# Low parts in two portions, gate chunks one step sooner, and the gate's variance summed on ScalarE

### Which function is being tuned?

```python
x = x + conv(layernorm_channels(x))              # 7 x 7 kernels computed per pixel
t = to_tokens(x)                                 # 50176 tokens of 64 channels
n = (t - mean(t)) / sqrt(var(t) + 1e-5)          # the gate's and the experts' input
logits = n @ Wg + bg
top_w, top_i = top_k(logits, 2); top_w = softmax(top_w)
t = t + sum over the 2 chosen e of top_w[e] * (gelu(n @ W1[e] + b1[e]) @ W2[e] + b2[e])
```

### What was edited?

The low part of the maps is computed in two column halves, the first after unit 3 and the second after unit 5; what waits for it counts two signals a step. A gate chunk is loaded one step earlier in the load queue. The square of a chunk becomes seven activations, each of which also gives the sum of its 64 columns, and VectorE's reduction goes.

```diff
@@ -708,7 +708,7 @@
 
 
     XN = D * P8 * WP
-    XR, PR, BR, XC, SQ, RR = 8, 6, 3, 3, 2, 3
+    XR, PR, BR, XC, RR = 8, 6, 3, 3, 3
     GS = len(STRIP_SETS[0])
     tab = tables
 
@@ -733,7 +733,7 @@
         u_ps = ctx.enter_context(nc.psum_tensor("u_ps", [P, 512], F32))
 
         xc = [sb(f"gate_xc{i}", [P, CHUNK]) for i in range(XC)]
-        sq = [sb(f"gate_sq{i}", [P, GROUP, C]) for i in range(SQ)]
+        sq = sb("gate_sq", [P, GROUP, C])
         eps_t = sb("gate_eps_t", [P, 1])
         raw = [sb(f"gate_raw{i}", [P, BATCH, GROUP, E]) for i in range(2)]
         var = [sb(f"gate_var{i}", [P, BATCH, GROUP]) for i in range(2)]
@@ -808,7 +808,6 @@
         cen_out = sem("gate_cen_out")
         raw_out = sem("gate_raw_out")
         squared = sem("gate_squared")
-        var_done = sem("gate_var_done")
         std_done = sem("gate_std_done")
         own = sem("gate_own")
         gap_done = sem("gate_gap_done")
@@ -872,7 +871,7 @@
                 if n >= XR:
                     was, kind = divmod(n - XR, GS)
                     if kind == 0:
-                        sp.wait_ge(x_lo, was + 1)
+                        sp.wait_ge(x_lo, 2 * (was + 1))
                     else:
                         sp.wait_ge(z_done, NU * was + LAST_UNIT[kind] + 1)
                 par, g, top = quarter_of(t)[1], t % G, IN0[r]
@@ -931,8 +930,8 @@
                     load_step(t + 1)
                 if 0 <= t - 2 < STEPS:
                     store(t - 2)
-                if t in chunk_at:
-                    load_chunk(chunk_at[t])
+                if t + 1 in chunk_at:
+                    load_chunk(chunk_at[t + 1])
             sp.wait_ge(table_done, 1)
             sp.dma_start(tile_table[:, :].rearrange("(j p) c -> p j c", p=P),
                          table_i[:, :, :]).then_inc(table_out, 16)
@@ -1009,12 +1008,14 @@
                 if k == 0 and b >= 2:
                     act.wait_ge(own, (b - 2) * BATCH_OPS + 2)
                 nc.scalar.activation(raw[b % 2][:, k, :, :], now[:, :, C:C + E], ACT.Copy).then_inc(raw_out, 1)
-                if n >= SQ:
-                    act.wait_ge(var_done, n - SQ + 1)
-                nc.scalar.activation(sq[n % SQ][:, :, :], now[:, :, 0:C], ACT.Square, scale=0.125).then_inc(squared, 1)
+                if k == 0 and b >= 2:
+                    act.wait_ge(std_done, b - 1)
+                for j in range(GROUP):
+                    nc.scalar.activation(sq[:, j, :], now[:, j, 0:C], ACT.Square, scale=0.125,
+                                         accum_out=var[b % 2][:, k, j:j + 1]).then_inc(squared, 1)
 
             def deviation(b):
-                act.wait_ge(var_done, BATCH * (b + 1))
+                act.wait_ge(squared, GROUP * BATCH * (b + 1))
                 if b >= 1:
                     act.wait_ge(own, (b - 1) * BATCH_OPS + 1)
                 nc.scalar.activation(std[:, :], var[b % 2][:, :, :].rearrange("p n j -> p (n j)"),
@@ -1061,7 +1062,7 @@
                 r, n = strip_of(t, i), GS * t + i
                 if u == 0:
                     pe.wait_ge(b_lo, t + 1)
-                    pe.wait_ge(x_lo, t + 1)
+                    pe.wait_ge(x_lo, 2 * (t + 1))
                 elif u == LAST_UNIT[0] + 1 or u == LAST_UNIT[1] + 1:
                     pe.wait_ge(x_in[n % XR], raw_uses(n % XR, n))
                 if NU * t + u >= 3:
@@ -1103,7 +1104,7 @@
                 seen = sum(2 * 16 * len(pieces(m)) for m in range(n + 1) if m % XC == n % XC)
                 pe.wait_ge(xc_in[n % XC], seen)
                 if n >= 1:
-                    pe.wait_ge(squared, n)
+                    pe.wait_ge(squared, GROUP * n)
                 placed_by_now = [b for t, b in place_at.items() if t < step_of(n)]
                 if placed_by_now:
                     pe.wait_ge(own, max(placed_by_now) * BATCH_OPS + 27)
@@ -1115,7 +1116,7 @@
 
             def counts(b):
                 pe.wait_ge(scanned, 2 * (b + 1))
-                pe.wait_ge(squared, 1 + max(n for n in range(CHUNKS) if step_of(n) <= placing_step(b)))
+                pe.wait_ge(squared, GROUP * (1 + max(n for n in range(CHUNKS) if step_of(n) <= placing_step(b))))
                 last = upto[:, :, BB - 1]
                 nc.tensor.matmul(u_ps[:, 0:DUOS], tab.before_p[:, :], last, start=True, stop=True)
                 nc.tensor.matmul(u_ps[:, 64:64 + DUOS], tab.every_p[:, :], last, start=True,
@@ -1144,16 +1145,21 @@
 
         @block.vector
         def _(dve):
-            def low_parts(t):
-                slot = GS * t % XR
+            def low_band(t):
                 dve.wait_ge(b_hi, t + 1)
                 if t >= 2:
                     dve.wait_ge(z_done, NU * (t - 2) + LAST_UNIT[0] + 1)
                 nc.vector.tensor_tensor(band_lo[t % 2][:, :], band[t % BR][:, :],
                                         band_hi[t % 2][:, :].bitcast(F32), ALU.subtract).then_inc(b_lo, 1)
+
+            def low_maps(t, part):
+                slot = GS * t % XR
+                cols = slice(XN // 2 * part, XN // 2 * (part + 1))
                 dve.wait_ge(x_hi, t + 1)
-                nc.vector.tensor_tensor(xq_lo[t % 2][:, :], xq[slot][:, :],
-                                        xq_hi[t % 2][:, :].bitcast(F32), ALU.subtract).then_inc(x_lo, 1)
+                if t >= 2:
+                    dve.wait_ge(z_done, NU * (t - 2) + LAST_UNIT[0] + 1)
+                nc.vector.tensor_tensor(xq_lo[t % 2][:, cols], xq[slot][:, cols],
+                                        xq_hi[t % 2][:, cols].bitcast(F32), ALU.subtract).then_inc(x_lo, 1)
 
             def weigh(t, u):
                 i, ((m, q), (m1, _)) = UNITS_OF[quarter_of(t)[0]][u]
@@ -1167,11 +1173,6 @@
                                         z_ps[(NU * t + u) % 3][0:MF, :, 0:CN].rearrange("p m (d x) -> p m d x", d=D),
                                         by.unsqueeze(2).broadcast_to([MF, 2, D, 2 * W]),
                                         ALU.mult).then_inc(weighted, 1)
-
-            def variance(n):
-                dve.wait_ge(squared, n + 1)
-                nc.vector.tensor_reduce(var[n // BATCH % 2][:, n % BATCH, :], sq[n % SQ][:, :, :], AX_X,
-                                        ALU.add).then_inc(var_done, 1)
 
             def wide(stat, n=E):
                 return stat[:, :].unsqueeze(2).broadcast_to([P, BB, n])
@@ -1291,7 +1292,9 @@
             dve.wait_ge(wg_done, 1)
             nc.vector.tensor_copy(tab.gate_rhs[:, C:C + E], u_ps[:, 0:E]).then_inc(rhs_ready, 1)
             dve.wait_ge(set_up, RR + 3)
-            low_parts(0)
+            low_band(0)
+            low_maps(0, 0)
+            low_maps(0, 1)
             for t in range(LAST):
                 if t in R_NEED:
                     dve.wait_ge(r_ready, max(part for part in range(len(R_PARTS)) if R_NEED[part] == t) + 1)
@@ -1303,15 +1306,16 @@
                     if u == 1 and t in place_at:
                         scan(place_at[t])
                     if u == 3 and t + 1 < STEPS:
-                        low_parts(t + 1)
+                        low_band(t + 1)
+                        low_maps(t + 1, 0)
+                    if u == 5 and t + 1 < STEPS:
+                        low_maps(t + 1, 1)
                     if u == 4 and t in rank_at:
                         first_choice(rank_at[t])
                     if u == 4 and t in place_at:
                         fill_rows(place_at[t])
                     if u == 5 and t in rank_at:
                         second_choice(rank_at[t])
-                    if u == 6 and t in chunk_at:
-                        variance(chunk_at[t])
                     if u == 7 and t in rank_at:
                         number_duo(rank_at[t])
                     if u == 7 and t in place_at:
```

### What did one profiled run look like?

How to read it: one execution, slowest core, us unless ns; L and a number is a source line. 1 busy time by engine, 2 the same in 40 slices (tenths; PEclk the granted TensorE clock), 3 DMA queues, 4 the chain that set the end, 5 groups by cost and what they waited for, 6 DMA issues and landing times. The chain is left out here.

```text
span 2595.8 us, 34530 instructions
## 1 busy us (share of the span) xinstructions
PE 2024.0 (78%) x10208; PEld 1239.5 (48%) x10208; DVE 1503.0 (58%) x2687; ACT 850.8 (33%) x1540; POOL 956.7 (37%) x1011
## 2 busy tenths in 40 slices
PE   8949889898889998899988321577877787877765
PEld 5735444454444554445544321455555554555544
DVE  4536566567778678787978444244444444444434
ACT  4521112122222222223222221355554554545530
POOL 6110000004242242441443566255555555555540
PEclk9969999999999999999989555788898988888975
DMA  9877777777776777777774221667666666676539
GB/s 288 179 157 186 192 177 178 197 189 198 189 194 170 205 200 185 203 200 190 214 191 107 67 61 47 192 195 202 190 197 198 189 194 191 190 203 191 159 109 343
DMA packets 284719, 474.18 MB, mean 183 GB/s; under 512 B 116145, under 2 KB 188388, under 8 KB 261566
## 3 DMA queue, kind: packets, MB, share of 16 engines
q1 hardware_dynamic: 247965, 423.23, 60.7%
q0 software_dynamic: 30528, 34.27, 4.7%
q10 hardware_dynamic: 6048, 14.57, 1.5%
HBM read 392.67 MB, written 81.93 MB: 183 GB/s over the span
## 5 line engine op out<-in xcount | busy, mean ns | idle before, releaser
L967 POOL DMA_INDIRECT token_rows<-gate_rows,gate_index x392 | 412.7, 1053 | 1022.1 <-DVE gate_index L1286 909.3
L1166 DVE TENSOR_TENSOR prod<-z_ps,r_all 119x896 f32<-119x896 f32 x512 | 544.5, 1084 | 202.2 <-PE z_ps L1079 112.1
L1498 POOL DMA_INDIRECT mixed<-exp_mix,exp_xt x474 | 481.2, 1015 | 417.9 <-DVE exp_mix L1636 270.4
L1083 PE MATMUL z_ps<-xq,band 112*119 112x448 f32 x1024 | 444.7, 569 | 46.2 <-DVE prod L1166 42.0
L1565 PE MATMUL exp_h_ps<-exp_tok,exp_pack 128*128 128x384 f32 x1264 | 301.3, 387 | 152.5 <-DVE exp_tok L1615 135.2
L1521 ACT ACTIVATE exp_hid<-exp_h_ps,exp_pack 128x384 f32<-128x384 f32 x632 | 343.4, 578 | 136.7 <-remote 73.3
L1565 PEld LDWEIGHTS exp_h_ps<-exp_tok,exp_pack 128*128 128x128 f32 x1264 | 243.2, 211 | 253.7 <-DVE exp_tok L1615 170.1
L1615 DVE CAST exp_tok<-exp_x_ps 128x384 fp32r<-128x384 f32 x158 | 88.0, 557 | 405.1 <-remote 244.9
L1083 PEld LDWEIGHTS z_ps<-xq,band 112*119 112x119 f32 x1024 | 183.6, 189 | 260.1 <-issue 189.7
L1096 PE MATMUL o_ps<-prod,pick 119*32 119x448 f32 x2048 | 246.1, 574 | 26.6 <-issue 19.5
L1577 PE MATMUL exp_y_ps<-exp_hid,exp_pack 128*64 128x384 f32 x1264 | 256.8, 530 | 0.0
(11 more groups left out here) (205 smaller groups left out, 2146.9 us busy)
## 6 DMA issues: line engine op xcount, KB each, us to landing
xq<-xs SPq DMA_DIRECT2D x192, 896.0 KB
exp_pack<-packs SPq DMA_DIRECT2D x316, 321.5 KB
exp_xt<-token_rows SPq DMA_DIRECT2D x158, 120.0 KB
xs<-xpad SPq DMA_DIRECT2D x32, 448.0 KB, 5.8
xin<-in_x_dram SPq DMA_DIRECT2D x8, 1568.0 KB, 11.3
co<-ob SPq DMA_DIRECT2D x512, 24.5 KB
merge_yt<-mixed ACTq DMA_DIRECT2D x28, 448.0 KB, 5.7
mixed<-exp_mix,exp_xt POOLq DMA_INDIRECT x474
```

Source lines behind the costliest of these rows:

```text
L967: pool.indirect_dma_start(out=token_rows[:, :], out_offset=bass.IndirectOffsetOnAxis(ap=index[b % RR][:, j:j + 1], axis=0), in_=rows[b % R ...
L1083: mm = nc.tensor.matmul(zt, band[t % BR][rows_in, at:at + MF], maps, start=True, stop=True)
L1166: nc.vector.tensor_tensor(prod[(NU * t + u) % PR][:, :, :].rearrange("p m (d x) -> p m d x", d=D), z_ps[(NU * t + u) % 3][0:MF, :, 0:CN].r ...
L1498: pool.indirect_dma_start(out=mixed[:, :], out_offset=bass.IndirectOffsetOnAxis(ap=xt[t % XT][:, j, ROW_ID:ROW_ID + 1].bitcast(U32), axis= ...
```

### How fast was the old version?

| what | value |
|---|---|
| time, median of 3 (lowest to highest) | 2604.15 us (2598.9 to 2623.92) |
| time of the profiled execution | 2597.57 us |
| its span in the profile | 2595.8 us |
| mean granted TensorE clock | 0.871 |
| TensorE (matmul) busy, whole span | 2024.0 us, 78% |
| VectorE busy | 1503.0 us, 58% |
| ScalarE busy | 850.8 us, 33% |
| 450 to 1380 us (930 us): TensorE busy | 831.6 us |
| 450 to 1380 us: VectorE busy | 707.8 us |
| 450 to 1380 us: ScalarE busy | 225.5 us |

### Faster or slower?

Change in run time: +2.3%.

The changed kernel takes 2664.6 us (median of 10 runs, 2654.15 to 2677.1) against 2597.3 us before (median of 10, 2591.09 to 2625.54) on the same chip: a ratio of 1.0234, with a 95% interval of 1.019 to 1.0278. It is slower; whether by more than 2% the interval leaves open. The profiled execution took 2668.7 us, 71.1 us more than the one before, at the same granted clock (0.873 against 0.871).

What follows compares the result with a forecast made beforehand. The prediction took VectorE and TensorE to run nearly abreast in the convolution-and-gate stage. Chunk 25, variance 13 and split 6, less 7 for the squares, made 37 us saved: 2567 us, range 2530 to 2608.

Steps and rivals of the forecast that it cites:

- strongest way to the other side: VectorE's wait for the deviation swallows the chunk's gain; squares lengthen the last 14 chunks by 28 us: 2626 us.
- splitting the 2.28 us subtraction in two lets products in between and should return 6 us: Convolution-and-gate stage: halving VectorE's subtraction returns about a third of TensorE's 17.7 us accumulator wait, 6 us.
- two main waits: TensorE, 450 to 1380 us: 35.3 us for a gate chunk's transfer, 17.7 us for VectorE to free an accumulator.
- The 35.3 us of waiting for the chunk are gone.: Convolution-and-gate stage: loading the gate chunk one step sooner removes TensorE's whole 35.3 us wait for its transfer.
- 25 of them return: Of the 35.3 us, 0.7 counted as saved, 25 us, since VectorE waits for ScalarE's deviation in ranking steps anyway.
- Waiting for a quarter's last stores one step earlier costs a few microseconds on the load queue, which has slack.: Load queue: the earlier wait for a quarter's last stores costs a few microseconds, with no term in the sum.
- The variance taken off VectorE returns 13 us in the placing steps.: Token-placing steps under convolution: VectorE loses 0.61 us a chunk over 21 chunks, saving 13 us.
- The squares cost 7 us in the last 14 chunks.: After the convolution: ScalarE's seven squares add about 1 us a chunk, up to 14 us, half counted, 7 us.

### Why was the prediction wrong?

The forecast was 2567 us, 37 us below the 2604.15 us it started from. The measured time is 2664.6 us, 67 us above the 2597.3 us of the runs of before beside it, and 39 us above the 2626 us that the prediction gave for its strongest way to the other side.

The main cause is the step "splitting the 2.28 us subtraction in two lets products in between and should return 6 us". With that split alone undone, the ratio to the kernel before falls from 1.0234 to 1.0013: the two portions cost 2.2% of the time, about 57 us of 2574, which is all of the loss but what lies within the interval of 1.0013 (0.998 to 1.0046). The halves do not cost it by their own length (two halves of 1.22 us against one of 2.28) nor by their place: with the halves right behind each other the ratio was still 1.0179. They cost it through GpSimd, which the prediction did not look at. In the ranking steps GpSimd issues 14 scatters, one every 1.27 us, about 18 us in a row. In this stretch TensorE's signals that an accumulator is ready come late (one of them 8.6 us behind the recorded end of its matmuls), and VectorE stands free beside complete accumulators, up to 9.9 us at a time. Before the change this took 69.5 us in the steps with the gate. One scatter in a run used to fall behind the subtraction and was held by it, up to 3.08 us in place of 0.97, which broke the run; behind a half it takes 2.00 us at most. With the halves this idle time was 140.6 us, 71 us more, where the steps with the gate took 65 us longer.

The trace of the kernel before had the sign of it: between 450 and 1380 us TensorE stood 19.5 us ahead of the sums of products with nothing named, which is more than the 17.7 us that the prediction called one of its two main waits, and VectorE waited 42.5 us for signals whose sender was not named. The prediction gave neither a term.

Three runs show this link to the scatters. With the two portions kept and the scatters spaced out by VectorE's products, the idle time beside complete accumulators was 0.0 us and the ratio 0.9984 (0.9955 to 1.0013). With the scatters spaced and the subtraction whole, the ratio was 0.9977, so that the portions cost nothing measurable there. With a single pause put into each run of scatters, the ratio was 1.0005 and that idle time 72.9 us, back at its level of before. The idle time is a measure of the loss only roughly: without it altogether the kernel was no faster than before, as other waits took its place, and with the chunk loaded late it was 121 us at the full loss (ratio 1.0234). Why TensorE's signals are late during a run of scatters stays open: nothing in the program makes TensorE wait directly for GpSimd, and ScalarE and VectorE wait only for scatters of three batches earlier. That a pause of about 2 us is enough was not isolated, since the one put in was mostly longer (3.49 us in the median); what speaks for it is that in the trace of before the nine runs of scatters with the longest hold-up have 2.3 us of this idle time on average and the other ten 4.9 us.

The other steps:

- "The 35.3 us of waiting for the chunk are gone." This held: no such wait is left in the profile. "25 of them return" did not. With the chunk put back to its late place the ratio stayed 1.0234 (1.0193 to 1.0276). In the kernel with the whole subtraction, VectorE waited before the reciprocal of the deviation 74.5 us (40.9 for ScalarE's deviation and 33.6 with nothing named) against 55.2 before the change, 19.3 us more. ScalarE reaches the deviation only behind the next maps' high part, 1.90 us, and a table load, 1.28 us, in the timeline. So the first half of the way to the other side that the prediction named, the wait for the deviation swallowing the chunk's gain, is borne out for about half of the 35.3 us; it makes no loss by itself. The rest is not traced in full, but the next point bears on it.
- "Waiting for a quarter's last stores one step earlier costs a few microseconds on the load queue, which has slack." The queue stood for them 33.8 us in the kernel with the whole subtraction, 11.3 us at each of three quarter ends, against 3.3 us in all before. ScalarE's wait for the maps, which come by the same queue, grew from 14.0 to 41.2 us, and with the chunk loaded late it was 13.6 us. This term was too small on the queue; what it cost of the kernel's time was not isolated.
- "The variance taken off VectorE returns 13 us in the placing steps." VectorE's busy time fell by 20 us, but the time did not show it: with the variance back on VectorE, and one square a chunk again, the ratio was 1.0200 (1.0149 to 1.0251) against 1.0234: beside the loss no gain can be seen. Without the loss, in the kernel with the whole subtraction, it cannot be seen either (1.0013). The likeliest reading, not isolated, is that the work taken off VectorE became wait for TensorE and ScalarE.
- "The squares cost 7 us in the last 14 chunks." They took 1.5 us a chunk against 0.55, as the lower bound had it, and the stretch behind the convolution grew by 7.8 us; with the squares undone it was back, at 153.7 us against 156.4. This term was of the right size.

So without the portions' cost the sum would not have held either: the earlier chunk and the squares on ScalarE together came to no change, 1.0013.

### What carries over to other kernels?

Before an instruction is split or moved, look at what runs beside it on the engines that share nothing with it in the program: a long VectorE operation can be the pause that keeps a run of GpSimd's indirect transfers from slowing the others (here 2.2% of the time). Where an engine stands free beside work that the records call finished, add that time up; no engine's busy time shows it. Spacing 14 issues out removed it here and with it the loss, but gained nothing beyond, since other waits took over. A line of waits with nothing named in the trace of before (here 19.5 and 42.5 us) deserves a term or a reason before a sum is made. An engine's shorter program is worth nothing while another's program order (here ScalarE's: high part, table load, deviation) ends the wait.

### What did the runs show of the hardware?

- While GpSimd issues indirect transfers back to back, every 1.27 us, TensorE's ready signals come several microseconds late (by the records an accumulator's matmuls ended at 1270.50 us, its signal came at 1279.11). TensorE also issues slowly: in the timeline at 1327 to 1332 us its matmuls of 0.36 us start 1.4 us apart with nothing named that they wait for. With the issues spaced out, none of VectorE's idle time beside complete accumulators was left (0.0 against 140.6 us).
- VectorE's subtraction with both inputs in SBUF holds up GpSimd's issue of an indirect transfer: 0.97 us alone, 3.08 us at most behind 2.28 us of subtraction, 2.00 us at most behind 1.22.
- An activation that also gives a sum is two instructions, here of 0.25 and 0.24 us for 64 columns; seven such pairs took 1.5 us.
